# Down stage of a two-layer block: the seventh product's sum kept apart and added once, with three loads moved in the queue

## What was changed

In the down stage GpSimd's three adds of each pair go away, and `p1s`, `u2`, `u3` with them. A product is added once to the quarter of y where it belongs alone, by VectorE from its bank, right behind the product: P6, P5, P2, P7, P4, P3 in each pair. P1, which belongs to all four quarters, is summed up over the visits in eight tiles of its own, `p1`: ScalarE copies the first visit's P1 there, VectorE adds the others', and in the last visit GpSimd adds `p1` to three quarters of y (`add_p1`). The first quarter still gets P1 through P2's bank. The rows y of the first visit are asked for one pair earlier, before the weights of that step, and VectorE waits for them, not GpSimd. One operand split (T1) moves ahead of the others. The steps of the row statistics at the very end are cut up anew. In the queue of SyncE, gate/up's first weights go between the last load and the last two stores of the sums of x1, the first token block goes ahead of the last store of sums, and the next two go ahead of the chunk's x1 stores.

```diff
@@ attention, SyncE @@
-            if c == CHUNKS - 1:
-                self.dq.all_stored(sp, UNITS_EARLY)
-                gu.load_tokens(sp, 0)
-                for s in range(2):
-                    sp.wait_ge(self.xe_out[s], 32 * TT // 2)
-                gu.load_tokens(sp, 1)
-                gu.load_tokens(sp, 2)
...
             if c == CHUNKS - 2:
                 for n in range(TT):
                     self.xe_load(sp, n, self.xe[n % 2])
+                    if n == TT - 1:
+                        sp.wait_ge(self.scores_ready, TT * CHUNKS)
+                        self.dq.all_stored(sp, 2 * KT)
+                        for j in range(2):
+                            gu.load_weights(sp, j)
                     if n:
                         self.xe_store(sp, n - 1, self.xe[(n - 1) % 2])
+                self.dq.all_stored(sp, UNITS_EARLY)
+                gu.load_tokens(sp, 0)
                 self.xe_store(sp, TT - 1, self.xe[(TT - 1) % 2])
-                sp.wait_ge(self.scores_ready, TT * CHUNKS)
-                self.dq.all_stored(sp, 2 * KT)
-                for j in range(2):
-                    gu.load_weights(sp, j)
+                for s in range(2):
+                    sp.wait_ge(self.xe_out[s], 32 * TT // 2)
+                gu.load_tokens(sp, 1)
+                gu.load_tokens(sp, 2)
@@ down stage, SyncE @@
+            if visit == 0 and j + 2 < TOKEN_PAIRS:
+                self.load_sums(sp, j + 2)
             if j + 2 < PAIRS:
                 self.load_weights(sp, FIRST_PAIR + j + 2)
             operands(j, ("T3",))
-            if visit == 0 and 2 <= tp + 1 < TOKEN_PAIRS:
-                self.load_sums(sp, tp + 1)
@@ down stage, GpSimd @@
-            add(jj, "22")
+            if j >= first + 2:
+                rstd(2 * (j - 2 - first))
+                rstd(2 * (j - 2 - first) + 1)
             if j + 1 < PAIRS:
                 self.sums_last(pool, jj + 1)
-                add(jj + 1, "21")
-                add(jj + 1, "12")
+                if j + 1 >= first:
+                    add_p1(jj + 1)
@@ down stage, ScalarE @@
+            if name == "P1" and h == HALVES:
+                if of_pair(jj)[0] == 0:
+                    tp = of_pair(jj)[1]
...
+                    act.activation(self.p1[tp][:, :], ps[:, bank, :], ACT.Copy).then_inc(self.p1s_done, 1)
@@ down stage, VectorE: add_corner(name, jj) @@
+            if name == "P1":
+                if early:
+                    return
+                y, done = self.p1[tp][:, :], self.p1_added
...
+            elif name == "P6":
+                y, done = even[:, BANK:HID], self.u2_done
+                if early:
+                    self.y_loaded(dve, tp)
...
+            elif name == "P5":
+                y, done = odd[:, BANK:HID], self.c22_done
...
+            dve.tensor_tensor(y, ps[:, bank, :], y, ALU.add).then_inc(done, 1)
@@ TensorE @@
+            elif third and name == "P2" and j3 >= TOKEN_PAIRS:
+                pe.wait_ge(self.p1_added, j3 - TOKEN_PAIRS + 1)
```

More of the change, by code:

```diff
@@ L1045, in weight_loads @@
     return sum(len(parts(i - FIRST_PAIR)) if i >= FIRST_PAIR else 1 for i in range(jj % 2, jj + 1, 2))
-FIRST_SPLIT = {"B11": 298, "T2": 299, "T1": 300, "B21": 301, "T3": 302, "T4": 303, "B22": 304}
+FIRST_SPLIT = {"T1": 297, "B11": 298, "T2": 299, "B21": 300, "T3": 301, "T4": 302, "B22": 303}
 FIRST_AFTER = {"T1": "P6", "B21": "P7", "T3": "R1", "T4": "R3", "B22": "P4"}
@@ L1142, in __init__ @@
         self.td = {b: Map(nc, at[b]).put(f"e_{b}", [P, 2, DEEP, BANK], F32R) for b in at}
+        free = [keep["work_at"] + 2048 * i for i in (3, 5, 0, 2, 4, 1)]
+        free += [keep["k_at"] + 16384 + 8192 * i + 6144 for i in range(2)]
+        self.p1 = [Map(nc, free[t]).put(f"e_p1{t}", [P, BANK], F32) for t in range(TOKEN_PAIRS)]
         places = [keep["v_at"] + 12288 + 16384 * i for i in range(4)]
@@ L1153, in __init__ @@
         self.y_in, self.y11_done, self.y_sum = [sem(f"e_y_in{s}") for s in range(4)], sem("e_y11_done"), sem("e_y_sum")
+        self.p1_added = sem("e_p1_added")
         self.var_done, self.rstd_done, self.normed, self.stored = (
@@ L1412, in sync @@
                 continue
+            if last and j == TILES - 1:
+                self.load_third(sp, 0, "T1")
             if j:
@@ L1429, in sync @@
             if last and j == TILES - 1:
-                self.load_third(sp, 0, "T1")
                 self.dq.all_stored(sp, UNITS)
@@ L1506, in gpsimd_third, with add_p1 @@
         norm = Steps(pool, self.pool_step, 0)
[L1508 to L1530, removed]
+        def add_p1(jj):
+            tp, at = of_pair(jj)[1], jj - TOKEN_PAIRS
+            pool.wait_ge(self.p1_added, (VISITS - 2) * TOKEN_PAIRS + tp + 1)
+            c22, c21 = (self.y[2 * tp + 1][:, bass.ts(h, BANK)] for h in (1, 0))
+            c12, p1 = self.y[2 * tp][:, BANK:HID], self.p1[tp][:, :]
+            pool.wait_ge(self.u3_done, full(at))
+            pool.tensor_tensor(out=c22, in0=c22, in1=p1, op=ALU.add).then_inc(self.y_sum, 1)
+            pool.wait_ge(self.c21_done, full(at))
+            pool.tensor_tensor(out=c21, in0=c21, in1=p1, op=ALU.add).then_inc(self.y_sum, 1)
+            pool.wait_ge(self.u2_done, full(jj))
+            pool.tensor_tensor(out=c12, in0=c12, in1=p1, op=ALU.add).then_inc(self.y_sum, 1)
         def rstd(t):
@@ L1538, in gpsimd_third @@
         self.sums_last(pool, FIRST_PAIR)
-        add(FIRST_PAIR, "21")
-        add(FIRST_PAIR, "12")
+        first = PAIRS - TOKEN_PAIRS
         for j in range(PAIRS):
             jj = FIRST_PAIR + j
-            visit, tp = of_pair(jj)
             if j + 1 < PAIRS:
                 self.sums_first(pool, jj + 1)
-            add(jj, "22")
+            if j >= first + 2:
+                rstd(2 * (j - 2 - first))
+                rstd(2 * (j - 2 - first) + 1)
             if j + 1 < PAIRS:
                 self.sums_last(pool, jj + 1)
-                add(jj + 1, "21")
-                add(jj + 1, "12")
[L1551 to L1555, removed]
+                if j + 1 >= first:
+                    add_p1(jj + 1)
+        for t in LAST_ROWS:
+            rstd(t)
     def scalar(self, act):
@@ L1563, in scalar @@
                 act.wait_ge(self.ready, n)
-            if name in ("P1", "R1"):
+            if name == "P1" and h == HALVES:
+                if of_pair(jj)[0] == 0:
+                    tp = of_pair(jj)[1]
+                    act.wait_ge(self.c12_done, FIRST_PAIR - 2 if tp < 2 else FIRST_PAIR)
+                    act.wait_ge(self.c22_done, full(FIRST_PAIR - 3 if tp < 2 else FIRST_PAIR - 1))
+                    act.wait_ge(self.c21_done, full(FIRST_PAIR - 3 if tp < 2 else FIRST_PAIR - 1))
+                    act.activation(self.p1[tp][:, :], ps[:, bank, :], ACT.Copy).then_inc(self.p1s_done, 1)
+            elif name in ("P1", "R1"):
                 if jj >= 2:
[L1566 to L1569, removed]
+                    if is_rest(jj - 2):
                         act.wait_ge(self.c12_done, jj - 1)
@@ L1643, in statistics @@
                 dve.wait_ge(self.c21_done, full(jj))
-                dve.wait_ge(self.c22_done, full(jj))
+                dve.wait_ge(self.u3_done, full(jj))
             else:
@@ L1648, in statistics, with half_statistics @@
             layer_norm_steps(dve, self.y[t], self.stats[:, t, :, :], self.mv[:, t, :], step, self.var_done)
[L1650 to L1655, removed]
+        def half_statistics(t, half):
+            jj = FIRST_PAIR + PAIRS - 1
+            if t % 2 and half:
+                dve.wait_ge(self.u3_done, full(jj))
+            elif t % 2:
+                dve.wait_ge(self.c21_done, full(jj))
+            elif half:
+                dve.wait_ge(self.c12_done, jj + 1)
+            else:
+                dve.wait_ge(self.y11_done, PAIRS)
+            return dve.bn_stats(self.stats[:, t, half, :], self.y[t][:, bass.ts(half, BANK)])
@@ new lines, in add_corner @@
+        def add_corner(name, jj):
+            j, (visit, tp) = jj - FIRST_PAIR, of_pair(jj)
+            at, early, base = jj - TOKEN_PAIRS, jj - FIRST_PAIR < TOKEN_PAIRS, 3 * (jj % 2)
+            k = 3 * tp if visit == VISITS - 1 else 0
+            even, odd = self.y[2 * tp], self.y[2 * tp + 1]
+            bank = base + {"P1": 0, "P2": 0, "P6": 1, "P7": 1, "P4": 1, "P5": 2, "P3": 2}[name]
+            if name == "P1":
+                if early:
+                    return
+                y, done = self.p1[tp][:, :], self.p1_added
+                dve.wait_ge(self.p1s_done, FIRST_PAIR + tp + 1)
+                if visit > 1:
+                    dve.wait_ge(done, j - 2 * TOKEN_PAIRS + 1)
+            elif name == "P6":
+                y, done = even[:, BANK:HID], self.u2_done
+                if early:
+                    self.y_loaded(dve, tp)
+                else:
+                    dve.wait_ge(self.c12_done, at + 1)
+            elif name == "P5":
+                y, done = odd[:, BANK:HID], self.c22_done
+                if visit == VISITS - 1:
```

(51 more changed lines are left out.)

## The program it belongs to

```python
x = layernorm(x + attn(x))          # 2048 tokens x 1024, one head of 256, softmax over 2048 keys, projection Wo
Wg, Wu, Wd = dequant4(gate), dequant4(up), dequant4(down)   # 4-bit weights, groups of 128 rows
h = silu(x @ Wg) * (x @ Wu)         # 2048 x 2752
x = layernorm(x + h @ Wd)           # 2048 x 1024
```

## The kernel as it stood

| what | value |
|---|---|
| median of 3 runs | 1779.84 us (1777.4 to 1782.02) |
| the profiled execution's own time, its span | 1781.59 us, 1779.8 us |
| busy: PE, PEld, DVE, ACT, POOL | 1688.0, 1381.9, 1323.6, 609.6, 941.8 us |
| 390 to 400 us: PE busy, granted clock, DMA | 2.11 of 10 us, 0.80, 371 GB/s |
| 400 to 405 us: PE busy, granted clock | 2.78 of 5 us, 0.50 |
| 1300 to 1340 us (first visit of down): PE, DVE, POOL busy | 32.43, 31.50, 22.22 of 40 us |
| 1340 to 1380 us (same): PE, DVE, POOL busy, granted clock | 31.36, 26.89, 20.09 of 40 us, 0.96 |
| 1380 to 1420 us (end of it): PE, DVE, POOL busy, granted clock | 33.62, 26.37, 27.23 of 40 us, 0.91 |
| 1540 to 1580 us (visits two and three): PE, DVE, POOL busy | 39.77, 31.88, 23.58 of 40 us |
| 1700 to 1740 us (last visit): PE, DVE, POOL busy | 35.77, 31.00, 27.58 of 40 us |
| 1740 to 1780 us (its end and the tail): PE, DVE, POOL busy | 24.43, 25.90, 20.84 of 40 us |

### Profiler output for the unedited kernel

The page is one execution under the profiler, slowest core; times in us unless marked ns, Lnnn a source line. Parts: engine busy times, 40 slices in busy tenths (PEclk is TensorE's granted clock), DMA queues, the critical chain, the costliest instruction groups (busy, mean ns, idle before and its releaser), DMA issues. The chain is left out here.

```text
span 1779.8 us, 22203 instructions
## 1 busy us (share of the span) xinstructions
PE 1688.0 (95%) x7680; PEld 1381.9 (78%) x7680; DVE 1323.6 (74%) x1734; ACT 609.6 (34%) x1046; POOL 941.8 (53%) x887
## 2 busy tenths in 40 slices
PE   8999999979999999989999999999978899999986
PEld 7888777757888888878888888888856688888764
DVE  7567777856778876645679888888686678878876
ACT  4223233333533233223432332332343333334343
POOL 4232534663455563552256666666354666666665
PEclk9999899999999999999999999999999999999999
DMA  6666463674446554343545465464655233333333
GB/s 217 224 209 224 147 221 127 249 282 175 158 139 202 181 178 152 151 162 137 172 158 197 157 207 192 176 214 166 231 164 173 78 95 113 96 100 113 119 131 130
DMA packets 111888, 298.74 MB, mean 168 GB/s; under 512 B 11509, under 2 KB 35281, under 8 KB 105376
## 3 DMA queue, kind: packets, MB, share of 16 engines
q1 hardware_dynamic: 84816, 198.34, 32.2%
q0 software_dynamic: 26384, 95.57, 15.9%
q10 hardware_dynamic: 576, 3.41, 0.5%
HBM read 202.04 MB, written 95.50 MB: 167 GB/s over the span
## 5 line engine op out<-in xcount | busy, mean ns | idle before, releaser
L1296 DVE TENSOR_TENSOR c_s<-c_sf,c_s 128x512 fp32r<-128x512 f32 (+2 forms) x296 | 243.7, 826 | 146.9 <-ACT c_s L1290 142.4
L1290 ACT ACTIVATE c_s<-c_sf 128x512 fp32r<-128x512 f32 (+2 forms) x296 | 168.6, 570 | 385.3 <-PE ps L92 256.3
L90 PE MATMUL ps<-c_T,c_s 128*128 128x512 f32 x680 | 266.8, 392 | 4.6 <-DVE c_s L1296 4.6
L91 PE MATMUL ps<-c_T,c_s 128*128 128x512 f32 x680 | 265.6, 391 | 0.0
L92 PE MATMUL ps<-c_T,c_s 128*128 128x512 f32 x680 | 265.2, 390 | 0.0
L90 PE MATMUL ps<-c_B,c_s 128*128 128x512 f32 x528 | 207.3, 393 | 0.3 <-DVE c_s L1296 0.3
L92 PE MATMUL ps<-c_B,c_s 128*128 128x512 f32 x528 | 206.4, 391 | 0.0
L91 PE MATMUL ps<-c_B,c_s 128*128 128x512 f32 x528 | 206.4, 391 | 0.0
L1530 POOL TENSOR_TENSOR e_y<-e_y,c_u 128x512 f32<-128x512 f32 x64 | 97.8, 1528 | 139.3 <-DVE c_u L1684 93.7
L90 PE MATMUL ps<-e_T,c_s 128*128 128x512 f32 x352 | 141.3, 401 | 22.1 <-DVE c_s L1296 13.6
L1296 DVE TENSOR_TENSOR c_s<-c_wf,c_s 128x512 fp32r<-128x512 f32 x130 | 119.7, 921 | 56.3 <-ACT c_s L1290 55.2
(11 more groups left out here) (191 smaller groups left out, 3937.2 us busy)
## 6 DMA issues: line engine op xcount, KB each, us to landing
c_wf<-w_in SPq DMA_DIRECT2D x42, 1024.0 KB, 7.0
hs<-c_h SPq DMA_DIRECT2D x88, 256.0 KB, 2.6
w_in<-d_val POOLq DMA_DIRECT2D x48, 448.0 KB, 6.6
c_hf<-hs SPq DMA_DIRECT2D x19, 768.0 KB, 4.8
a_x_f<-xT SPq DMA_DIRECT2D x32, 256.0 KB, 6.6
b_x<-x SPq DMA_DIRECT2D x16, 512.0 KB, 11.6
x_scratch<-b_x SPq DMA_DIRECT2D x16, 512.0 KB, 3.2
c_xs<-xe_scratch SPq DMA_DIRECT2D x8, 1024.0 KB, 7.0
```

The lines of the kernel that those rows point to most:

```text
L90: pe.matmul(out, lhs[0], rhs[0], start=first, stop=False, skip_group_check=chained)
L91: pe.matmul(out, lhs[0], rhs[1], start=False, stop=False, skip_group_check=chained)
L1290: act.activation(self.s_hl[b % 4][:, 0, 0:depth(jj), :], src, ACT.Copy).then_inc(self.shi_done, 1)
L1296: dve.tensor_tensor(self.s_hl[b % 4][:, 1, 0:k, :], src, self.s_hl[b % 4][:, 0, 0:k, :].bitcast(F32), ALU.subtract).then_inc(self.slo_done, 1)
```

## Forecast, written ahead of the run

The prediction took TensorE as the bound, 1688.0 of 1779.8 us busy. It summed 1779.8 - 12 - 18 - 7 - 1 = 1742 us and took 1744, 8 in 10 between 1732 and 1757.

## Measured

Faster: a run takes 2.7% less time than it did.

The changed kernel took 1731.99 us (median of 4 runs, 1727.83 to 1732.84) against 1780.43 us: ratio 0.9725, 95% interval [0.9705, 0.9746], 48.4 us faster. Its profiled execution took 1731.59 us, with a span of 1729.8 us.

The account below looks back on a forecast made before the run.

Parts of the forecast that it names:

- Attention's queue, 12 us: Last attention chunk: an earlier load of the first token block ends TensorE's 10.1 us wait and most slow clock; gain 12 us.
- The 2 to 3 us for the slow clock: Last attention chunk: most of the slow stretch behind the token-block wait, clock 0.50 for 5 us, goes; some 2 to 3 us.
- The first visit, 18 us: Down stage, first visit: GpSimd without adds is free, y rows come a pair earlier, P5 is added at once; gain 18 us.
- 15 of the 22 us: Down stage, first visit: part expected back of TensorE's waits for splits of block sums (13.2 us) and late last corner (8.4).
- 3 more from the clock: Down stage, first visit: granted clock rises from 0.91 to 0.96, worth 3 us.
- Visits two and three, nothing to win: Down stage, middle visits: TensorE is busy 39.77 of 40 us, so nothing can be won.
- VectorE's added load is harmless: Down stage, visits two and three: VectorE rises from 31.9 to about 34 of 40 us; nothing should be lost.
- The last visit, 7 us: Down stage, last visit: TensorE loses 5.9 + 5.0 us to u3 and last corner behind GpSimd's adds; gain 7 us.
- the tail, 1 us: End of the kernel: a gain of 1 us.
- The other side: Down stage: VectorE's 24 adds and wait for y delay splits; only attention's 12 us kept, 1784 us; slower given 0.03.

## Review

### Why the prediction was too high

The main cause of the outcome is the first of the four visits of the down stage: it shrank by 30.0 us of the 50.0 between the two profiled executions. The main cause there is that the rows of y came too late. With only their loads moved ahead of the weights and one pair earlier, and all adds kept, the old kernel took 1763.8 us, 17.0 us less, and the visit 94.0 us instead of 110.9. With everything changed but those loads put back, the kernel took 1755.1 us, 23.1 us more, and the visit 108.8 us. So the other changes gave 2.2 us of the visit while the rows were late and 13.1 us once they were early; the two parts need each other.

Point by point, forecast first:

- *Attention's queue, 12 us.* Measured 9.7 us in the two traces, and 10.3 us with the queue changed alone. The wait of 10.1 us went. The load was asked for 6.6 us earlier (383.85 against 390.42 us), less than the 8 to 12 us of the estimate. It landed 11.8 us earlier all the same (390.3 against 402.2 us), since it took 6.5 us and not 11.8, which the estimate had not foreseen. The 2 to 3 us for the slow clock did not come in this trace. In the kernel before, the matmuls behind the wait started 0.43 us apart (402.99 to 405.69 us), which is the 1.2 GHz level, and in the changed kernel there is such a stretch too, from 387.93 to 390.91 us, although TensorE had stood still for only 2.8 us ahead of it. In the run with GpSimd kept busy, whose attention is the same, a stop of 2.0 us there was followed by full speed, and the way from the last weighted sum to gate/up took 49.9 us, against 52.4 in the changed kernel and 62.2 before. A slow stretch stood at 355 to 360 us instead (granted clock 0.66), where the changed kernel has none. So these 2.5 us hang on where a slow stretch falls.
- *The first visit, 18 us.* Measured 30.0 us. This is the step that failed, and it failed in size: "I expect 15 of the 22 us, and 3 more from the clock". TensorE's waits gave 25.8 us where I had 15, the clock gave 2.1 where I had 3, and small gaps gave 2.2 where I had none. The mechanism named was half right. GpSimd did stand in front of its block sums waiting for rows (26.5 us), but freeing GpSimd was not enough: with the adds gone and the rows late, VectorE waited 29.7 us in its place, and TensorE behind it. The load had to move. In the kernel before the rows of the next pair were asked for at 1330.1 us, right behind the weights (1329.2 us), and GpSimd, idle for 5.1 us, could start on them only at 1337.8; that came back in six pairs. The requests and GpSimd's start, in the kernel before:

```profile
1329.16 0.37 SPq L1195 DMA_DIRECT2D c_hf<-hs  x1
...
1330.13 0.90 SPq L1240 DMA_DIRECT2D e_y<-x_scratch  x2
...
1337.77 1.28 POOL L1530 TENSOR_TENSOR e_y<-e_y,c_p1s 128x512 f32<-128x512 f32 x1 [5.08 <-DMA e_y<-x_scratch]
```

- *Why the 18 were too few.* Over the whole visit the profile before shows 24.9 us of idle time in 18 waits, of which 2.1 us in one wait are left; I had counted 21.6 and taken 15 of them, with no row behind that discount. A wait also costs more than its idle time: measured from start to start, at 0.2268 us for each matmul, those 18 waits cost 28.05 us, and the one that is left costs 2.3.
- *Visits two and three, nothing to win.* Measured 3.8 us. TensorE was shown busy 39.77 of 40 us there, and I took that for full. The 1008 matmuls of the two visits started over 233.6 us and now over 229.8, where 1008 x 0.2268 us is 228.6. The recorded duration of a matmul (0.39 us) is longer than the step to the next one (0.23 us), so a short gap disappears in it. The Trainium skill, page "Perfetto Trace Analysis", section "Identifying the Most-Contended Engine", warns that matmul busy time is no good measure of how close TensorE is to its limit; the 3.8 us behind a row of 39.77 of 40 agree. 0.9 us of the 3.8 is slow clock in the kernel before. With GpSimd's adds put back as idle work, which nobody waits for, these visits took 229.8 us all the same: the rest did not come from GpSimd's time. That it came from the removed dependences is concluded by exclusion, not shown.
- *VectorE's added load is harmless.* Right, and more so than forecast. I had 34 of 40 us for the middle visits; the changed kernel shows 29.8, less than the 31.9 before. The splits became shorter with GpSimd quiet, from 811 to 591 ns for those of block sums, and 24 adds of 0.68 us weigh less than that.
- *The last visit, 7 us, and the tail, 1 us.* Measured 5.5 and 1.0 us. Only 3.6 of the 5.5 came from waits, which the forecast was about; 1.3 came from a slow stretch that the changed kernel does not have there, and 0.6 from small gaps. Of 12.3 us idle 9.7 are left, all behind VectorE, whose row statistics and GpSimd's three adds stay in this visit. What TensorE still waits for there, 1591 to 1718 us of the changed kernel:

```profile
PE ps L90 <- DVE e_y L1706: 6.7, 5, 1.7
PE ps L90 <- DVE c_s L1302: 3.0, 4, 1.4
```

- *The other side.* I had feared that VectorE's new wait for the rows would block everything in the first visit and bring 1784 us. That wait is real: with the rows late it took 29.7 us and the visit 108.8. It was not priced right, as even then the kernel took 1755.1 us; and in the changed kernel the early load keeps it away.

The sum as it came, in us: 9.7 + 30.0 + 3.8 + 5.5 + 1.0 = 50.0 of span, where I had 12 + 18 + 0 + 7 + 1 = 38 and then took 2 off. The shortfall in the first visit (12.0) and the middle ones (3.8) was in part covered by attention and the last visit, which gave 3.8 us less than forecast.

What is still open is how the gain of the single sum in the first visit, 13.1 us with the rows early, splits up. The changed kernel lost 1.6 us of it to a slow stretch that the other three traces do not have, so at the same clock it is 14.7 us. GpSimd kept busy with idle work took 7.0 us of them back, and the late place of the fifth product's corner alone 2.2 us. The remaining 5.5 us no run has isolated. They are not waits of VectorE for GpSimd's results, as the profile with the rows early and the adds kept has no such wait in this visit. What it has is longer splits on VectorE: about 66 us of them in the visit, against 55 with the idle work on GpSimd and 46 in the changed kernel. So the idle work may have disturbed VectorE less than the real adds did; that is argued, not shown by a run of its own.

### What to carry to other kernels

When an engine waits for a load that the queue issues in program order, ask first whether the load can go out earlier. Moving the wait to another engine on the same path mostly moves it: here 26.5 us of one became 29.7 us of the other. Price a stretch by its steps, the count of matmuls times the start-to-start time of an undisturbed one (0.2268 us here), and not by the idle column: the first visit's 336 matmuls need 76.2 us, it had 34.7 us above that floor, the idle rows showed 24.9, and 30.0 could be had. Look at the granted clock of a stretch before comparing it with the same stretch of another run: a single slow stretch was worth 1.6 us here, as much as some of the effects looked for. And when load order and arithmetic change together, measure each alone: here 17.0 us came from one load's place in the queue with the arithmetic untouched.

### What the runs showed of the hardware

- VectorE's subtraction with two inputs in SBUF (128x384, fp32) took 591 ns on average for the sums of blocks while GpSimd was little busy (70.7 of 230 us) and 881 ns while GpSimd was busy 137 of 230 us with the extra operations; its additions with one input in PSUM (128x512) stayed at 685 to 689 ns. The Trainium skill, page "GPSIMD Engine Reference", section "1. Specifications", says that GpSimd shares its SBUF interfaces with VectorE and that they contend in VectorE instructions with two SBUF inputs; these numbers agree, for both kinds of instruction. The loss is uneven: 49% for these splits, but 4% (738 to 768 ns) for the splits of blocks taken straight from `c_hf` in the same stretches. I had not expected it, and it is why 24 more adds left VectorE less busy.
- A stop of 2.8 us in attention was followed, 1.1 us after matmuls had started again, by matmuls 0.43 to 0.57 us apart for 3 us in the changed kernel; in the kernel before a stop of 2.4 us at the same place was followed by full speed, and only the 10.1 us stop by the slow stretch. With GpSimd kept busy the stop there was 2.0 us and full speed followed (granted clock 1.00 from 385 to 398 us). Removing the long stop therefore did not by itself remove the slow stretch.
